# GpSimd's products with C in a selective scan: both halves in one instruction

## The chip, the cores and the metric

The kernel runs on one core of a Trainium2 chip. The metric is the device time of one execution in microseconds, as the median of several runs. The core has TensorE (PE), VectorE (DVE), ScalarE (ACT), GpSimd (POOL) and SyncE (SP), which here issues all DMAs.

## The reference

The model is a small hybrid network over a batch of 4 images of 128 channels and 56 x 56 positions. Its first layer is a selective scan over the image in four directions, and the change is there:

```python
def step(hst, inp):
    d_l, dbu_l, b_l, c_l = inp
    hst = jnp.exp(d_l[..., None] * A) * hst + dbu_l[..., None] * b_l[:, :, None, :]
    y = jnp.einsum('bkdn,bkn->bkd', hst, c_l)
    return (hst, y)
```

The scan has 256 inner channels (two halves of 128), k = 4 directions, 16 states per channel and 3136 positions. For each state n the decay exp(delta A) and the input (delta u) B give a first-order recurrence along the positions. y is the sum over the 16 states of h times C. A message-passing convolution, an attention over similarities, expert layers and a channel attention follow; the change leaves them alone.

## The kernel before

`scan_stage` is run four times, once per image, in a loop. It walks through 256 steps s: four chunks c of 784 positions, in each four directions k, in each the 16 states n. A quarter q is one chunk and direction, 16 steps. A step computes one state for both halves of the channels, 128 partitions by 784 columns per half, and every engine has its own program of these steps; only semaphores order them against each other.

SP loads, for each step, two rows (B and C of the state, 784 numbers each) broadcast to all partitions into a ring of four (L697). The load of step s waits until step s-4 has been used: `b_ready` from ScalarE and `g1_ready` from GpSimd (L694, L695). In the same queue stands the load of delta and delta u of the next quarter (`load_pair`, L688), issued behind the rows of n = 4.

ScalarE makes the decays by an exponential (L742 for half 0, into PSUM, L748 for half 1) and copies B into PSUM (L754). In every third step (`on_vector`: s mod 3 = 2) it also copies B for half 0 (L738).

GpSimd makes the injection of half 0, delta u times B (`inject`, L712), two steps ahead and into a ring of three, except for the steps that are `on_vector`, where VectorE does it (L788). GpSimd then multiplies the states h of each half by C (L720 for half 0, L726 for half 1) into the ring g of four.

VectorE runs the recurrence of half 0 (L801), the injection of half 1 (L806) and the recurrence of half 1 (L815), in this order, with h in a ring of three. At n = 1 and n = 2 of a quarter it adds the finished sums of the quarter before into y (`add_sums`, L778): half 0 at n = 1, half 1 at n = 2, each between L806 and L815. After the last step both adds stand at the end.

TensorE sums g over the 16 states in PSUM by multiplying with the identity (L828 for half 0, L834 for half 1, each as 512 and 272 columns); it waits for g of each half by its own semaphore. At n = 0 it waits until VectorE has taken the previous sums.

GpSimd's order in a step s is: wait for the state of half 0, g of half 0, the injection of step s+2, wait for the state of half 1, g of half 1.

Of the kernel before, what the change touches and what calls it, by code (L numbers as in the profile page):

```python
# [5 lines left out]
ALU = mybir.AluOpType  # L6
# [5 lines left out]
P = 128  # L12
# [6 lines left out]
CH = L // NCH  # L19
# [611 lines left out]
def scan_stage(nc, y, bc, dd, w):  # L631

    ROWS, AHEAD, GROWN, HIDDEN, PRODS = 4, 3, 3, 3, 4
    BOTH = 3
    STEPS = NCH * 4 * NST
    with ExitStack() as ctx:
        sb, ps, sem = opened(nc, ctx, "sc")
        rows = sb("rows", [P, ROWS, 2, CH])
# [4 lines left out]
        h = sb("h", [P, HIDDEN, 2, CH])  # L643
        g = sb("g", [P, PRODS, 2, CH])
# [6 lines left out]
        a0_ready, a1_ready, b_ready, saved = sem("a0_ready"), sem("a1_ready"), sem("b_ready"), sem("saved")  # L651
        b0_ready, dbu0_made = sem("b0_ready"), sem("dbu0_made")
        dbu0_ready, dbu1_ready, h0_ready, h1_ready = sem("dbu0_ready"), sem("dbu1_ready"), sem("h0_ready"), sem("h1_ready")
        g0_ready, g1_ready, summed0, summed1 = sem("g0_ready"), sem("g1_ready"), sem("summed0"), sem("summed1")
        y_added0, y_added1 = sem("y_added0"), sem("y_added1")

        def where(s):
# [20 lines left out]
        with nc.Block() as block:  # L678
            @block.sync
            def _(sync):  # L680
                def load_pair(q):
                    k, cc = spot(q)
                    if q >= 2:
                        sync.wait_ge(dbu1_ready, (q - 1) * NST)
                        sync.wait_ge(dbu0_ready, injected_before((q - 1) * NST))
                        sync.wait_ge(a1_ready, (q - 1) * NST)
                        sync.wait_ge(a0_ready, (q - 1) * NST)
                    sync.dma_start(pair[:, q % 2, :, :, :], dd[k, cc]).then_inc(pair_loaded[q % 2], 16)  # L688

                load_pair(0)  # L690
                for s in range(STEPS):
                    q, c, k, n = where(s)
                    if s >= ROWS:
                        sync.wait_ge(b_ready, s - ROWS + 1)  # L694
                        sync.wait_ge(g1_ready, s - ROWS + 1)  # L695
                    k, cc = spot(q)
                    sync.dma_start(rows[:, s % ROWS, :, :].rearrange("p a l -> p (a l)"),  # L697
                                   bc[k, cc, n:n + 1].rearrange("n a l -> n (a l)").to_broadcast([P, 2 * CH])).then_inc(rows_loaded[s % ROWS], 16)
                    if n == ROWS and q + 1 < NCH * 4:
                        load_pair(q + 1)  # L700

            @block.gpsimd
            def _(pool):
                def inject(s):
                    q, c, k, n = where(s)
                    pool.wait_ge(rows_loaded[s % ROWS], 16 * (s // ROWS + 1))
                    if n == 0:
                        pool.wait_ge(pair_loaded[q % 2], 16 * (q // 2 + 1))
                    i = injected_before(s)
                    if i >= AHEAD:  # L710
                        pool.wait_ge(h0_ready, (i - AHEAD) // (BOTH - 1) * BOTH + (i - AHEAD) % (BOTH - 1) + 1)
                    pool.tensor_tensor(dbu[:, i % AHEAD, :], pair_at(s, 0, 1), rows[:, s % ROWS, 0, :], ALU.mult).then_inc(dbu0_ready, 1)  # L712

                inject(0)
                inject(1)
                for s in range(STEPS):
                    pool.wait_ge(h0_ready, s + 1)
                    if s >= PRODS:
                        pool.wait_ge(summed0, s - PRODS + 1)
                    pool.tensor_tensor(g[:, s % PRODS, 0, :], h[:, s % HIDDEN, 0, :], rows[:, s % ROWS, 1, :], ALU.mult).then_inc(g0_ready, 1)  # L720
                    if s + 2 < STEPS and not on_vector(s + 2):
                        inject(s + 2)
                    pool.wait_ge(h1_ready, s + 1)
                    if s >= PRODS:
                        pool.wait_ge(summed1, s - PRODS + 1)
                    pool.tensor_tensor(g[:, s % PRODS, 1, :], h[:, s % HIDDEN, 1, :], rows[:, s % ROWS, 1, :], ALU.mult).then_inc(g1_ready, 1)  # L726

            @block.scalar
            def _(act):
# [40 lines left out]
            @block.vector  # L770
            def _(dve):
                def add_sums(half, q):
                    k, cc = spot(q)
                    dve.wait_ge(summed1 if half else summed0, (q + 1) * NST)
                    v = spatial_view(y[:, half, :], k, cc)
                    if q >= 1:
                        dve.wait_ge(y_added1 if half else y_added0, q)
                    dve.tensor_tensor(v, v, ps_y[:, half, 0:CH].rearrange("p (a b) -> p a b", b=HW), ALU.add)\  # L778
                        .then_inc(y_added1 if half else y_added0, 1)

                for s in range(STEPS):
                    q, c, k, n = where(s)
                    order = slice(None, None, 1 if k < 2 else -1)
                    if on_vector(s):
                        dve.wait_ge(b0_ready, made_before(s) + 1)
                        if n == 0:
                            dve.wait_ge(pair_loaded[q % 2], 16 * (q // 2 + 1))
                        dve.tensor_tensor(ps_a[:, 0:CH], pair_at(s, 0, 1), ps_a[:, 0:CH], ALU.mult).then_inc(dbu0_made, 1)  # L788
                        dve.wait_ge(dbu0_made, made_before(s) + 1)
                        decay, input_ = a_first[:, made_before(s) % 2, order], ps_a[:, 0:CH][:, order]  # L790
                    else:
                        dve.wait_ge(dbu0_ready, injected_before(s) + 1)
                        decay, input_ = ps_a[:, 0:CH][:, order], dbu[:, injected_before(s) % AHEAD, order]
                    dve.wait_ge(a0_ready, s + 1)
                    if s >= HIDDEN:
                        dve.wait_ge(g0_ready, s - HIDDEN + 1)
                    if c >= 1:
                        dve.wait_ge(saved, s - 4 * NST + 1)
                    if s >= HIDDEN:
                        dve.wait_ge(saved, min(s - HIDDEN + 1, (NCH - 1) * 4 * NST))  # L800
                    dve.tensor_tensor_scan(h[:, s % HIDDEN, 0, order], decay, input_,  # L801
                                           state[:, k, n, 0:1] if c else 0.0, ALU.mult, ALU.add).then_inc(h0_ready, 1)
                    dve.wait_ge(b_ready, s + 1)
                    if n == 0:
                        dve.wait_ge(pair_loaded[q % 2], 16 * (q // 2 + 1))
                    dve.tensor_tensor(ps_b[:, 0:CH], pair_at(s, 1, 1), ps_b[:, 0:CH], ALU.mult).then_inc(dbu1_ready, 1)  # L806
                    if q >= 1 and n == 1:
                        add_sums(0, q - 1)
                    if q >= 1 and n == 2:
                        add_sums(1, q - 1)  # L810
                    dve.wait_ge(a1_ready, s + 1)
                    dve.wait_ge(dbu1_ready, s + 1)
                    if s >= HIDDEN:
                        dve.wait_ge(g1_ready, s - HIDDEN + 1)
                    dve.tensor_tensor_scan(h[:, s % HIDDEN, 1, order], a[:, s % GROWN, order], ps_b[:, 0:CH][:, order],  # L815
                                           state[:, k, n, 1:2] if c else 0.0, ALU.mult, ALU.add).then_inc(h1_ready, 1)
                add_sums(0, NCH * 4 - 1)
                add_sums(1, NCH * 4 - 1)

            @block.tensor  # L820
            def _(pe):
                for s in range(STEPS):
                    q, c, k, n = where(s)
                    pe.wait_ge(g0_ready, s + 1)
                    if n == 0 and q >= 1:
                        pe.wait_ge(y_added0, q)
                    for lo, hi in ((0, 512), (512, CH)):
                        m = pe.matmul(ps_y[:, 0, lo:hi], w["ident"][:, :], g[:, s % PRODS, 0, lo:hi], start=(n == 0), stop=(n == NST - 1))  # L828
                    m.then_inc(summed0, 1)
                    pe.wait_ge(g1_ready, s + 1)  # L830
                    if n == 0 and q >= 1:
                        pe.wait_ge(y_added1, q)
                    for lo, hi in ((0, 512), (512, CH)):
                        m = pe.matmul(ps_y[:, 1, lo:hi], w["ident"][:, :], g[:, s % PRODS, 1, lo:hi], start=(n == 0), stop=(n == NST - 1))  # L834
                    m.then_inc(summed1, 1)
# [1037 lines left out]
```

## Time and profile before

| | us |
|---|---|
| median of 3 runs | 12889.56 (12885.74 to 12897.25) |
| the profiled execution, its own time | 12893.82 |
| its span, first to last instruction | 12892.2 |
| TensorE busy | 9153.5 (71%) |
| VectorE busy | 9181.4 (71%) |
| ScalarE busy | 5316.3 (41%) |
| GpSimd busy | 7014.2 (54%) |
| first and last instruction on a state, L801 and L726 | 296.6 to 6514.3 |
| mean granted TensorE clock | 0.808 |

Busy times are summed over the whole span. The four scans lie in the first half of it, each some 1280 us long with other stages between them, so a share of the span says little about them. The rows below are from stretches inside the scans.

### The profile page before, as it was taken

To read this page: it belongs to the slowest core of one execution; us is meant where nothing else is said; L and a number is where in the kernel's file an instruction comes from. 1 tells how busy PE (TensorE), PEld (TensorE's weight loads), DVE (VectorE), ACT (ScalarE), POOL (GpSimd) and SP (SyncE) were. 2 spreads that over 40 slices of the span, in tenths; PEclk is the share of its full clock that TensorE was granted. 3 is DMA by queue.
4 is the path that set the end of the run, shared out by engine and by line. 5 is a ranking of instruction groups with operands and counts; after the bars stand their busy time and mean duration, and the time that the engine had idled before them with its cause. 6 is when DMAs were issued, how large, how long until landed. Compare 5 with 4: busy or idle time off the path is not lost. (4 is left out here: it accounts for less than half of the span.)

```text
span 12892.2 us, 112606 instructions
## 1 busy us (share of the span) xinstructions
PE 9153.5 (71%) x30176; PEld 5396.4 (42%) x30176; DVE 9181.4 (71%) x9297; ACT 5316.3 (41%) x8680; POOL 7014.2 (54%) x3984
## 2 busy tenths in 40 slices
PE   5766666676666766667769998989898984535345
PEld 2333333333323333233349997555555572212122
DVE  6999869999689996899951111546363626797878
ACT  3655535555355553555510002646464611121211
POOL 4999849999399993899920000010101006383754
PEclk6888868888688887788889998989898965656566
DMA  3444425444254442444410000000000030000000
GB/s 123 185 180 180 150 95 190 182 180 167 80 192 180 181 175 77 184 181 180 181 65 0 0 0 25 0 13 0 13 0 13 0 106 17 13 0 13 1 12 5
DMA packets 211018, 1140.91 MB, mean 88 GB/s; under 512 B 23673, under 2 KB 31809, under 8 KB 198186
## 3 DMA queue, kind: packets, MB, share of 16 engines
q1 hardware_dynamic: 210602, 1136.40, 23.8%
q8 instruction: 135, 2.21, 0.1%
q14 instruction: 281, 2.30, 0.1%
HBM read 998.23 MB, written 138.08 MB: 88 GB/s over the span
## 5 line engine op out<-in xcount | busy, mean ns | idle before, releaser
L834 PE MATMUL sc_ps_y<-sc_g,ident 128*128 128x512 f32 (+1 forms) x4096 | 1819.2, 572 | 1132.2 <-POOL sc_g L726 945.0
L828 PE MATMUL sc_ps_y<-sc_g,ident 128*128 128x512 f32 (+1 forms) x4096 | 1878.3, 588 | 575.2 <-POOL sc_g L720 322.7
L726 POOL TENSOR_TENSOR sc_g<-sc_h,sc_rows 128x784 f32<-128x784 f32 x1024 | 1894.0, 1850 | 113.0 <-DVE sc_h L815 94.7
L720 POOL TENSOR_TENSOR sc_g<-sc_h,sc_rows 128x784 f32<-128x784 f32 x1024 | 1902.6, 1858 | 38.4 <-DVE sc_h L801 29.8
L834 PEld LDWEIGHTS sc_ps_y<-sc_g,ident 128*128 128x128 f32 x4096 | 788.2, 208 | 2086.6 <-POOL sc_g L726 1271.8
L828 PEld LDWEIGHTS sc_ps_y<-sc_g,ident 128*128 128x128 f32 x4096 | 862.0, 224 | 1546.6 <-issue 843.6
L815 DVE TENSOR_TENSOR_SCAN sc_h<-sc_a,sc_state,sc_ps_b 128x784 f32<-128x784 f32 x768 | 1417.7, 1846 | 63.7 <-issue 3.6
L712 POOL TENSOR_TENSOR sc_dbu<-sc_pair,sc_rows 128x784 f32<-128x784 f32 x684 | 1273.4, 1862 | 72.3 <-DMA sc_rows<-scan_rows 72.3
L754 ACT COPY sc_ps_b<-sc_rows 128x784 f32<-128x784 f32 x1024 | 836.5, 817 | 953.2 <-DVE sc_h L815 948.8
L427 PE MATMUL sp_sums<-maps,w_scnn 128*128 x7920 | 1209.1, 322 | 8.6 <-DVE sp_mark L434 8.6
L427 PEld LDWEIGHTS sp_sums<-maps,w_scnn 128*128 128x128 f32 x7920 | 1208.1, 200 | 9.3 <-issue 9.3
L742 ACT ACTIVATE sc_ps_a<-sc_pair,w_A 128x784 f32<-128x784 f32 x684 | 627.9, 918 | 1010.0 <-DVE sc_h L801 870.8
L806 DVE TENSOR_TENSOR sc_ps_b<-sc_pair,sc_ps_b 128x784 f32<-128x784 f32 x1024 | 979.5, 957 | 0.0
L748 ACT ACTIVATE sc_a<-sc_pair,w_A 128x784 f32<-128x784 f32 x1024 | 955.3, 933 | 0.0
L801 DVE TENSOR_TENSOR_SCAN sc_h<-sc_ps_a,sc_state,sc_dbu 128x784 f32<-128x784 f32 x512 | 934.2, 1825 | 0.0
L439 DVE SCALAR_TENSOR_TENSOR maps<-sp_sums,maps 128x112 f32 x440 | 181.2, 412 | 1030.7 <-PE sp_sums L427 1030.7
L207 POOL TENSOR_TENSOR lna_diag<-ident,lna_rstd 112x448 f32<-112x448 f32 x28 | 25.9, 934 | 1569.2 <-DVE lna_rstd L231 1569.1
L1034 PE MATMUL rb_score<-xn_parts,rb_key 128*112 128x448 f32 x2352 | 729.9, 421 | 62.1 <-ACT rb_prob L1056 54.3
L1384 PE MATMUL ca_ps_t<-ident,ca_head_out 112*128 112x112 f32 x112 | 50.2, 449 | 955.4 <-DVE ca_head_out L1447 955.4
L1027 PE MATMUL rb_acc<-rb_prob,rb_val 112*128 112x448 f32 x1568 | 708.1, 541 | 0.0
L1086 DVE TENSOR_TENSOR rb_prob<-rb_prob,inv_row 112x448 f32<-112x448 f32 x784 | 490.0, 625 | 287.4 <-ACT rb_prob L1056 283.7
L1020 POOL COPY rb_val<-xt 112x128 f32 (+1 forms) x112 | 51.4, 459 | 1068.6 <-PE rb_acc L1027 1068.6
(297 smaller groups left out, 16604.2 us busy)
## 6 DMA issues: line engine op xcount, KB each, us to landing
sc_rows<-scan_rows SPq DMA_DIRECT2D x1024, 784.0 KB, 4.0
scan_steps<-pr_pair SPq DMA_DIRECT2D x128, 784.0 KB, 3.2
sc_pair<-scan_steps SPq DMA_DIRECT2D x64, 1568.0 KB, 7.8
ex_up<-in_w SPq DMA_DIRECT2D x16, 1024.0 KB, 5.0
ex_down<-in_w SPq DMA_DIRECT2D x16, 1024.0 KB, 5.3
xb<-in_x SPq DMA_DIRECT2D x8, 1568.0 KB, 6.7
scan_rows<-pr_xd SPq DMA_DIRECT2D x16, 392.0 KB, 5.7
x_after_layer<-so_res SPq DMA_DIRECT2D x28, 224.0 KB, 1.9
```

The lines of the kernel that those rows point to most:

```text
L427: m = pe.matmul(sums[:, g, 0:2 * HW], wdir[:, t, :], line(g, place(i, 0), t), start=(t == 0), stop=(t == 8))
L712: pool.tensor_tensor(dbu[:, i % AHEAD, :], pair_at(s, 0, 1), rows[:, s % ROWS, 0, :], ALU.mult).then_inc(dbu0_ready, 1)
L720: pool.tensor_tensor(g[:, s % PRODS, 0, :], h[:, s % HIDDEN, 0, :], rows[:, s % ROWS, 1, :], ALU.mult).then_inc(g0_ready, 1)
L726: pool.tensor_tensor(g[:, s % PRODS, 1, :], h[:, s % HIDDEN, 1, :], rows[:, s % ROWS, 1, :], ALU.mult).then_inc(g1_ready, 1)
L748: act.activation(a[:, s % GROWN, :], pair_at(s, 1, 0), ACT.Exp, scale=w["A"][:, k, 1, n:n + 1]).then_inc(a1_ready, 1)
L754: act.copy(ps_b[:, 0:CH], rows[:, s % ROWS, 0, :]).then_inc(b_ready, 1)
L801: dve.tensor_tensor_scan(h[:, s % HIDDEN, 0, order], decay, input_, state[:, k, n, 0:1] if c else 0.0, ALU.mult, ALU.add).then_inc(h0_read ...
L806: dve.tensor_tensor(ps_b[:, 0:CH], pair_at(s, 1, 1), ps_b[:, 0:CH], ALU.mult).then_inc(dbu1_ready, 1)
L815: dve.tensor_tensor_scan(h[:, s % HIDDEN, 1, order], a[:, s % GROWN, order], ps_b[:, 0:CH][:, order], state[:, k, n, 1:2] if c else 0.0, A ...
L828: m = pe.matmul(ps_y[:, 0, lo:hi], w["ident"][:, :], g[:, s % PRODS, 0, lo:hi], start=(n == 0), stop=(n == NST - 1))
L834: m = pe.matmul(ps_y[:, 1, lo:hi], w["ident"][:, :], g[:, s % PRODS, 1, lo:hi], start=(n == 0), stop=(n == NST - 1))
L1034: m = pe.matmul(score[0:BT, 0:SUB], key[:, r, a, :], xn[:, b, cut(c)], start=(n == 0), stop=(n == 2))
```

## The change

GpSimd's two multiplications of a step become one, over 2 x 784 columns; the row of C is read twice by a broadcast over the middle dimension. It waits for the states of both halves. The injection of step s+2 moves ahead of it. One semaphore `g_ready` stands for `g0_ready` and `g1_ready` everywhere: for SP's row loads, for VectorE's waits before it overwrites a state, and for TensorE's two halves. GpSimd waits only for `summed1` before it overwrites g.

```diff
@@ sync
                     if s >= ROWS:
                         sync.wait_ge(b_ready, s - ROWS + 1)
-                        sync.wait_ge(g1_ready, s - ROWS + 1)
+                        sync.wait_ge(g_ready, s - ROWS + 1)
@@ gpsimd
                 for s in range(STEPS):
-                    pool.wait_ge(h0_ready, s + 1)
-                    if s >= PRODS:
-                        pool.wait_ge(summed0, s - PRODS + 1)
-                    pool.tensor_tensor(g[:, s % PRODS, 0, :], h[:, s % HIDDEN, 0, :], rows[:, s % ROWS, 1, :], ALU.mult).then_inc(g0_ready, 1)
                     if s + 2 < STEPS and not on_vector(s + 2):
                         inject(s + 2)
+                    pool.wait_ge(h0_ready, s + 1)
                     pool.wait_ge(h1_ready, s + 1)
                     if s >= PRODS:
                         pool.wait_ge(summed1, s - PRODS + 1)
-                    pool.tensor_tensor(g[:, s % PRODS, 1, :], h[:, s % HIDDEN, 1, :], rows[:, s % ROWS, 1, :], ALU.mult).then_inc(g1_ready, 1)
+                    pool.tensor_tensor(g[:, s % PRODS, :, :], h[:, s % HIDDEN, :, :],
+                                       rows[:, s % ROWS, 1, :].unsqueeze(1).broadcast_to([P, 2, CH]), ALU.mult).then_inc(g_ready, 1)
@@ vector
                     if s >= HIDDEN:
-                        dve.wait_ge(g0_ready, s - HIDDEN + 1)
+                        dve.wait_ge(g_ready, s - HIDDEN + 1)
...
                     if s >= HIDDEN:
-                        dve.wait_ge(g1_ready, s - HIDDEN + 1)
+                        dve.wait_ge(g_ready, s - HIDDEN + 1)
@@ tensor
-                    pe.wait_ge(g0_ready, s + 1)
+                    pe.wait_ge(g_ready, s + 1)
...
-                    pe.wait_ge(g1_ready, s + 1)
+                    pe.wait_ge(g_ready, s + 1)
```

## Rows read from the trace of the kernel before

**Rows 1.** Page, VectorE's slices; then busy us by stretch, first quarter of scan 1.

```profile
DVE  6999869999689996899951111546363626797878
...
core 0: us, PE busy (x) PEld busy (x) DVE busy (x) ACT busy (x) POOL busy (x), PEclk, DMA share, GB/s
296.00:606.00 310.00, 217.87 (x500) 100.59 (x500) 303.46 (x219) 189.48 (x276) 306.12 (x171) 0.87 0.50 187
```

**Rows 2.** Groups of VectorE, 290 to 6540 us: busy, mean ns, idle before and releaser.

```profile
L815 DVE TENSOR_TENSOR_SCAN sc_h<-sc_a,sc_state,sc_ps_b 128x784 f32<-128x784 f32 x768 | 1417.7, 1846 | 63.7 <-issue 3.6
...
L815 DVE TENSOR_TENSOR_SCAN sc_h<-sc_a,sc_ps_b 128x784 f32<-128x784 f32 x256 | 457.2, 1786 | 21.0
...
L778 DVE TENSOR_TENSOR y<-y,sc_ps_y 128x784 f32<-128x784 f32 x128 | 165.0, 1289 | 8.0 <-PE sc_ps_y L834 4.6 <-PE sc_ps_y L828 3.4
```

**Rows 3.** Waits, 290 to 6540 us: total us, times, longest.

```profile
DVE sc_h L801 <- POOL sc_dbu L712: 91.2, 4, 22.9
...
POOL sc_dbu L712 <- DMA sc_rows<-scan_rows: 72.3, 10, 17.7
```

**Rows 4.** Timeline of VectorE in chunk 1: start, duration, instruction.

```profile
999.57 1.82 DVE L801 TENSOR_TENSOR_SCAN sc_h<-sc_ps_a,sc_state,sc_dbu 128x784 f32<-128x784 f32 x1
...
1014.23 1.82 DVE L801 TENSOR_TENSOR_SCAN sc_h<-sc_ps_a,sc_state,sc_dbu 128x784 f32<-128x784 f32 x1
...
1016.84 0.96 DVE L778 TENSOR_TENSOR y<-y,sc_ps_y 128x784 f32<-128x784 f32 x1
```

**Rows 5.** Timeline of VectorE in chunk 0, three steps apart.

```profile
301.04 1.77 DVE L801 TENSOR_TENSOR_SCAN sc_h<-sc_ps_a,sc_dbu 128x784 f32<-128x784 f32 x1
...
315.37 1.76 DVE L801 TENSOR_TENSOR_SCAN sc_h<-sc_ps_a,sc_dbu 128x784 f32<-128x784 f32 x1
```

**Rows 6.** Timeline of GpSimd in chunk 0, eight instructions apart, without idle between.

```profile
303.00 1.86 POOL L720 TENSOR_TENSOR sc_g<-sc_h,sc_rows 128x784 f32<-128x784 f32 x1
...
317.41 1.87 POOL L720 TENSOR_TENSOR sc_g<-sc_h,sc_rows 128x784 f32<-128x784 f32 x1
```

**Rows 7.** GpSimd's other multiplications: ns min/median/max of L1473; timeline row of L1464.

```profile
L1473 POOL TENSOR_TENSOR ca_mixed<-ca_score,ca_qkv x112: 4505/4510/6547, 10756.5 to 12727.3; 112x2048 f32<-112x2048 f32 x112
...
10752.07 0.40 POOL L1464 TENSOR_TENSOR ca_low<-ca_qkv,ca_kmin 112x128 f32<-112x128 f32 x1
```

**Rows 8.** Timeline: g of half 1 ended as L720 began, then SP's issue.

```profile
1087.17 1.86 POOL L720 TENSOR_TENSOR sc_g<-sc_h,sc_rows 128x784 f32<-128x784 f32 x1
...
1087.30 9.48 SPq L697 DMA_DIRECT2D sc_rows<-scan_rows  x3
```

**Rows 9.** Page, DMA issues; row loads at 286.5, and 452 to 530 us; timeline.

```profile
sc_rows<-scan_rows SPq DMA_DIRECT2D x1024, 784.0 KB, 4.0
...
sc_pair<-scan_steps SPq DMA_DIRECT2D x64, 1568.0 KB, 7.8
...
L697 SPq DMA_DIRECT2D sc_rows<-scan_rows x1: 427/427/427, 286.7 to 286.7; - x1
DMA to landing us min/median/max: 7.9/7.9/7.9
...
DMA to landing us min/median/max: 3.8/3.9/6.1
...
294.70 1.84 POOL L712 TENSOR_TENSOR sc_dbu<-sc_pair,sc_rows 128x784 f32<-128x784 f32 x1 [17.42 <-DMA sc_rows<-scan_rows]
```

**Rows 10.** Timeline: last scan of a quarter, and the first add behind it.

```profile
1408.29 1.85 DVE L815 TENSOR_TENSOR_SCAN sc_h<-sc_a,sc_state,sc_ps_b 128x784 f32<-128x784 f32 x1
...
1418.23 1.61 DVE L778 TENSOR_TENSOR y<-y,sc_ps_y 128x784 f32<-128x784 f32 x1
```

**Rows 11.** Timeline: TensorE's last sum of scan 4, at full clock.

```profile
6516.24 1.58 PE L834 MATMUL sc_ps_y<-sc_g,ident 128*128 128x512 f32 x4 [1.17 <-POOL sc_g L726]
```

**Rows 12.** Timeline: one half's sum at the lower clock.

```profile
1119.30 2.98 PE L834 MATMUL sc_ps_y<-sc_g,ident 128*128 128x512 f32 x4 [2.04 <-POOL sc_g L726]
```

**Rows 13.** Timeline: last g of half 1 in scan 4, and the last add.

```profile
6514.35 1.84 POOL L726 TENSOR_TENSOR sc_g<-sc_h,sc_rows 128x784 f32<-128x784 f32 x1 [0.91 <-DVE sc_h L815]
...
6517.86 1.59 DVE L778 TENSOR_TENSOR y<-y,sc_ps_y 128x784 f32<-128x784 f32 x1 [1.15 <-PE sc_ps_y L834]
```

More of the change, by code:

```diff
@@ L653, in scan_stage @@
         dbu0_ready, dbu1_ready, h0_ready, h1_ready = sem("dbu0_ready"), sem("dbu1_ready"), sem("h0_ready"), sem("h1_ready")
-        g0_ready, g1_ready, summed0, summed1 = sem("g0_ready"), sem("g1_ready"), sem("summed0"), sem("summed1")
+        g_ready, summed0, summed1 = sem("g_ready"), sem("summed0"), sem("summed1")
         y_added0, y_added1 = sem("y_added0"), sem("y_added1")
```

## Prediction, made before the changed kernel was run

> **What bounds the kernel now.** I began with the page's slices and the busy time by stretch [rows 1]: the four scans show as the slices in which VectorE stands at 9, and in the first scan's first 310 us VectorE is busy for 303.5 us, GpSimd for 306.1. Busy shares so close do not say who leads, so the second view was VectorE's groups over the stretch that holds all four scans, with the idle time before each [rows 2]. The reader is to see that VectorE hardly waits. The second scan L815 has 63.7 + 21.0 us of idle over 1024 steps, 83 ns each, put down to no other engine: its input is VectorE's own product just before. The one wait for GpSimd is 91.2 us in four pieces, the first injection of each scan, itself behind the first rows [rows 3]. The adds into y wait 8.0 us in eight pieces, all at the scans' ends.
>
> The timeline gives the cadence. From chunk 1 on, three steps take 1014.23 - 999.57 = 14.66 us on VectorE [rows 4]: two of 4.55 and one of 5.55, which has the extra product L788. In chunk 0 the scans have a constant start and three steps take 315.37 - 301.04 = 14.33 us [rows 5]. GpSimd's eight instructions for three steps run back to back in 317.41 - 303.00 = 14.41 us [rows 6], 1.80 us each from start to start. So VectorE sets the pace, GpSimd is 2% under it, and GpSimd's extra slack is the two adds into y per sixteen steps, on VectorE alone (0.96 or 1.61 us each) [rows 4, 10].
>
> I call steps A, B, C for s mod 3 = 0, 1, 2. C makes its injection on VectorE; injections for A and B steps are GpSimd's.
>
> **The merged instruction.** It removes 2 x 1.80 = 3.60 us of GpSimd per step and adds one of 1568 columns. The nearest row is L1473: 2048 columns, a multiply with a broadcast operand, median 4.51 us [rows 7]; less the 0.05 by which recorded ends overlap the next start, 4.46. The slope from 784 columns is (4.46 - 1.80)/1264 = 2.10 ns a column, the fixed part 0.15 us; L1464 with 128 columns at 0.40 us allows no more than that. So 1.80 + 784 x 0.0021 = 3.45 us. Its bounds are 3.60 (nothing saved; a middle-stride operand could even cost more) and 3.40 (L1464's whole 0.40 as the fixed part, no overlap). I take 3.45, as L1473 is the nearest in form. GpSimd's own work for three steps falls from 14.41 to 3 x 3.45 + 2 x 1.81 = 13.97 us. The 0.15 us x 1024 = 154 us saved are on an engine nobody waits for: worth nothing to the end. The lost instruction's wait does not move VectorE's 83 ns either.
>
> A rule against this price: the trace's L1473 reads runs of only 16 columns and stays at 4.51 us. The Trainium skill ("GPSIMD Engine Reference", section 7, Performance pitfalls for Q7 kernels) says that each separate read command costs about 102 cycles that don't overlap. If the second half were read by commands of its own, that would be some 0.09 us each as an estimate from that page, 3.54 to 3.62 us in place of 3.45; L1473's time, with 128 runs, speaks against it.
>
> **What becomes later.** g of half 0 used to be ready during the second scan; now both halves start at the end of that scan. Four readers of this must be followed.
>
> (a) The state buffers. The scan of step s+3 waits for g(s). It starts some 9.1 us after step s's end, and g ends 3.5 to 5 us after it: hidden.
>
> (b) The row loads, which share SP's queue with the pair loads. SP issues rows of step s+4 when g(s) is done. The issue follows the end by 0.13 us [rows 8], landing takes 4.0 us median [rows 9], and GpSimd starts 0.1 us after landing (issue 286.7, 7.9 to landing, start 294.70) [rows 9]: 4.23 us. Before, between g1(s) and the injection of s+4 lay at least g0, g1, g0: 5.4 us, so the load was always hidden. Now the injection of s+2 stands ahead of g(s). Between g(C) and the next A-injection only one g is left, 3.45 us; 4.23 us don't fit. So when GpSimd runs without waiting, its loop over three steps is 4.23 + 1.81 + 3.45 + 1.81 + 3.45 = 14.75 us, not 13.97. For B-injections g, an injection (5.26 us) cover the load, and C's row goes to ScalarE with several us to spare. 14.75 against VectorE's 14.66: GpSimd drifts back 0.1 us per three steps from chunk 1 on, and 14.75 - 14.33 = 0.42 in chunk 0. In 16 steps (5.33 cycles) that is 0.5 and 2.2 us. The pair load, 7.8 us, behind the row load of n = 4 [rows 9] makes the following rows land at 5 to 6 us; I add 0.7 us per 16 steps (half of the up to 1.5 over the median, as one such row in three is exposed fully). The adds give back 1.9 or 3.2 us per 16 steps. The drift thus stays bounded and below the 4 us after which a scan would lack its injection.
>
> (c) The adds into y. The first add at n = 1 needs TensorE's sum of half 0 of the last step before. From the end of the last step's second scan it comes 8.1 us later at a C start (1418.23 - 1410.14) and at a B start, 7.1 at an A start, where no extra product lies between [rows 10]. g of that step ends 3.45 plus a lag: with the injection ahead, 3.45 for an A step, 4.5 for B, 4.3 for C. TensorE adds 0.05 + 1.58 us for the half at full clock [rows 11], 2.98 when its clock is down [rows 12]; the granted clock in the scan is 0.87 [rows 1], so about three in ten are slow. Slack at full clock without drift: A start 7.1 - 5.9 = 1.2; B start 8.1 - 5.1 = 3.0; C start 8.1 - 6.1 = 2.0. From chunk 1 on, drift beyond GpSimd's first 0.6 us of spare is 0.6: no stall at full clock, and at slow clock 0.8, 0, 0, plus up to 0.4 where the pair load fell badly: a mean of 0.2 per boundary over both clocks. Eleven boundaries x 4 scans x 0.2 = 9 us. In chunk 0 the drift is 2.4: stalls of 0, 0.4 to 0.8, 1.2 and 0 at its four boundaries (B, C, A, B starts), 2.0 in all at full clock, 7.0 at slow; weighted 3.5 us, x 4 scans = 14 us. Behind the waiting add stand the second scan of that step and with it ScalarE's next copy, so a stall here moves everything.
>
> (d) The end of each scan. Now GpSimd starts half 1 at 6514.35, TensorE sums it by 6517.82, and the last add ends 6519.45; half 0's add lies under it [rows 11, 13]. After, g ends at 6514.35 + 3.5 = 17.86, half 0 is summed at 19.5, half 1 at 21.0, the first add runs 19.5 to 21.1, the second to 22.7. That is 3.25 us per scan, 13 us in all (with a slow TensorE clock 22).
>
> The start of a scan doesn't change: the same two injections stand first, and step 2 is a C step.
>
> Sum: 13 + 14 + 9 = 36 us over the profiled execution's 12893.8, 12930. That execution (span 12892.2 plus 1.6 around it) is 4.3 above the median 12889.6, so 12926 against the median.
>
> **Rivals.** (1) The cover holds: the row load is hidden after all or the drift never reaches an add. In its favour, the adds wait only at the ends now and the drift is a difference of a tenth of a us between sums. Then only (d) is left: +13 (8 to 25), 12903, within 0.2%. (2) GpSimd becomes the bound: the merged instruction saves nothing, or costs more. At 3.60 the loop is 15.04; at 3.71 (both recorded durations in full) 15.26, so 81.4 + 0.7 us per 16 steps against VectorE's 79 in chunk 0 and 80.7 later: 3.1 x 16 + 1.3 x 48 = 112, plus 13, about 13015. It decides from 3.60 up, where the sum is already some +90. Against it: L1473. (3) Faster: only if VectorE's 83 ns before L815 were due to the wait on g1. All of it gone is 85 us, less 13: 12818. Against it: half the idle stands in steps where that wait was satisfied long before. (4) The change doesn't do what it says (the broadcast is split into two instructions again): order (b) to (d) with g at 3.60, as (2), +90.
>
> **How the numbers follow.** Forecast (+20 to +70) 0.56; rival 1 0.28; rivals 2 and 4 0.12; rival 3 0.04. A measurement of this kernel can tell about 0.2%, 26 us, from no change. Of the forecast's chance a fifth lies below 26 us. Slower 0.45 + 0.12 = 0.57, same 0.11 + 0.28 = 0.39, faster 0.04. The range leaves out rival 3 and the far half of rival 2 and of rival 1's low end: 12893 to 12990.
>
> **What would show it.** L726's successor at 3.45 us, 1024 times (right) or over 3.6 (rival 2). GpSimd's wait for row loads, now 72.3 us and nearly all at the starts, should rise by a few hundred us, about one 0.7 us wait per three steps, in front of A-injections; if it doesn't, (b) is wrong. The adds L778 should show idle of some 25 to 45 us for TensorE instead of 8.0, more of it in chunk 0; the tail 5.2 us after the last scan should become 8.4. VectorE's L801 should wait for nothing new. The prediction is wrong if L801 waits for g or injections, or if TensorE's granted clock falls with its longer pauses so that it runs late at every boundary.

## Result: 0.5% slower, and the profile after

The changed kernel takes 12949.13 us (median of 5 runs, 12942.78 to 12968.79) against 12886.91 for the kernel before (median of 5, 12879.27 to 12897.25): ratio 1.0051, interval 1.0036 to 1.0066, or +62 us. The forecast was +36 us, with a range from +3 to +100. The profiled executions differ by less: spans of 12892.2 and 12947.5 us, +55.3. Taken from the first scan instruction of each of the four scans to the end of its last add, the scans take 5118.3 us before and 5177.0 now, +58.7; everything outside them takes 3.4 us less (7773.9 and 7770.5).

The page of the changed kernel: the busy times, and two of its costliest groups, both of GpSimd. L723 is the merged product and L712 the injection; the last column is the engine's idle time before them and what ended it.

```profile
span 12947.5 us, 110586 instructions
PE 9136.1 (71%) x30176; PEld 5500.2 (42%) x30176; DVE 9184.0 (71%) x9297; ACT 5314.3 (41%) x8680; POOL 6865.6 (53%) x2960
...
L723 POOL TENSOR_TENSOR sc_g<-sc_h,sc_rows 128x1568 f32<-128x1568 f32 x1024 | 3586.4, 3513 | 108.2 <-issue 74.5
...
L712 POOL TENSOR_TENSOR sc_dbu<-sc_pair,sc_rows 128x784 f32<-128x784 f32 x684 | 1269.7, 1856 | 318.7 <-DMA sc_rows<-scan_rows 303.3
```

GpSimd has lost 1024 instructions and 149 us of busy time. It now sits idle for 303 us until rows have landed, where it was 72 [rows 3].

VectorE's groups and its waits over the four scans, the lines that answer to [rows 2] and [rows 3]. L776 is the add into y, L799 and L813 are the scans.

```profile
L813 DVE TENSOR_TENSOR_SCAN sc_h<-sc_a,sc_state,sc_ps_b 128x784 f32<-128x784 f32 x768 | 1417.7, 1846 | 63.7 <-issue 3.6
...
L813 DVE TENSOR_TENSOR_SCAN sc_h<-sc_a,sc_ps_b 128x784 f32<-128x784 f32 x256 | 457.3, 1786 | 21.0
...
L776 DVE TENSOR_TENSOR y<-y,sc_ps_y 128x784 f32<-128x784 f32 x128 | 165.1, 1293 | 59.9 <-PE sc_ps_y L826 59.7
...
DVE sc_h L799 <- POOL sc_dbu L712: 94.6, 11, 23.1
...
POOL sc_dbu L712 <- DMA sc_rows<-scan_rows: 303.3, 310, 17.9
```

VectorE's own work is unchanged. Its idle before the adds rose from 8.0 to 59.9 us, and before the first scan of a step from 91.2 to 94.8. That is 51.9 + 3.6 = 55.5 us. Of the 58.7 us by which the scans are longer, 2.9 more are overlap that VectorE loses at its new waits: without a wait it starts an instruction some 0.09 us before the recorded end of the one before. The idle before the adds is waiting for TensorE's sum of half 0 (L826), in 27 pieces. The timeline of VectorE gives each of them: four of 5.30 us at the scans' ends (21.2), eight of 2.1 to 3.7 us at the second and third boundary of chunk 0 (24.9), fifteen smaller ones later (13.6).

The loop through the row load, GpSimd's timeline in chunk 0 (start, duration, instruction, idle before it):

```profile
514.76 1.88 POOL L712 TENSOR_TENSOR sc_dbu<-sc_pair,sc_rows 128x784 f32<-128x784 f32 x1 [0.67 <-DMA sc_rows<-scan_rows]
516.61 3.49 POOL L723 TENSOR_TENSOR sc_g<-sc_h,sc_rows 128x1568 f32<-128x1568 f32 x1
520.07 1.84 POOL L712 TENSOR_TENSOR sc_dbu<-sc_pair,sc_rows 128x784 f32<-128x784 f32 x1
521.87 6.97 POOL L723 TENSOR_TENSOR sc_g<-sc_h,sc_rows 128x1568 f32<-128x1568 f32 x2
529.58 1.84 POOL L712 TENSOR_TENSOR sc_dbu<-sc_pair,sc_rows 128x784 f32<-128x784 f32 x1 [0.73 <-DMA sc_rows<-scan_rows]
531.38 3.51 POOL L723 TENSOR_TENSOR sc_g<-sc_h,sc_rows 128x1568 f32<-128x1568 f32 x1
```

The pattern of three steps is: an injection that waits 0.7 us for its row, a product, an injection, two products. From 514.76 to 529.58 are 14.82 us, while VectorE's own cadence there is 14.33 [rows 5]. From 516.61 to 520.07, 3.46 us, is the price of a merged product.

Where it reaches VectorE, the third boundary of that chunk, in order of time (E is the end of a quarter's last scan, here 531.09 + 1.79 = 532.88):

```profile
531.09 1.79 DVE L813 TENSOR_TENSOR_SCAN sc_h<-sc_a,sc_ps_b 128x784 f32<-128x784 f32 x1
...
536.66 6.97 POOL L723 TENSOR_TENSOR sc_g<-sc_h,sc_rows 128x1568 f32<-128x1568 f32 x2
...
540.23 2.98 PE L826 MATMUL sc_ps_y<-sc_g,ident 128*128 128x512 f32 x4 [2.39 <-POOL sc_g L723]
...
543.24 0.97 DVE L776 TENSOR_TENSOR y<-y,sc_ps_y 128x784 f32<-128x784 f32 x1 [3.38 <-PE sc_ps_y L826]
```

The last product of the quarter starts 3.8 us after E, TensorE then sums half 0 at its lower clock (2.98 us, not 1.58), and the add comes 3.38 us late. Everything behind it on VectorE moves by that.

### The profile page after: what moved, and what is told of

The parts are those of the page before. It is cut to its first block and busy times, and to the rows that moved or that the text cites. A ratio compares the mean times of both kernels' runs of the same rounds, so it can differ in the third digit from the quotient of the medians.

```text
span 12947.5 us, 110586 instructions
## 1 busy us (share of the span) xinstructions
PE 9136.1 (71%) x30176; PEld 5500.2 (42%) x30176; DVE 9184.0 (71%) x9297; ACT 5314.3 (41%) x8680; POOL 6865.6 (53%) x2960
## 5 line engine op out<-in xcount | busy, mean ns | idle before, releaser
L723 POOL TENSOR_TENSOR sc_g<-sc_h,sc_rows 128x1568 f32<-128x1568 f32 x1024 | 3586.4, 3513 | 108.2 <-issue 74.5
L826 PE MATMUL sc_ps_y<-sc_g,ident 128*128 128x512 f32 (+1 forms) x4096 | 1970.7, 612 | 1606.5 <-POOL sc_g L723 1597.1
L826 PEld LDWEIGHTS sc_ps_y<-sc_g,ident 128*128 128x128 f32 x4096 | 839.0, 223 | 2646.0 <-POOL sc_g L723 1993.5
L832 PE MATMUL sc_ps_y<-sc_g,ident 128*128 128x512 f32 (+1 forms) x4096 | 1800.2, 568 | 171.1 <-DVE y L776 158.9
L813 DVE TENSOR_TENSOR_SCAN sc_h<-sc_a,sc_state,sc_ps_b 128x784 f32<-128x784 f32 x768 | 1417.7, 1846 | 63.7 <-issue 3.6
L712 POOL TENSOR_TENSOR sc_dbu<-sc_pair,sc_rows 128x784 f32<-128x784 f32 x684 | 1269.7, 1856 | 318.7 <-DMA sc_rows<-scan_rows 303.3
L832 PEld LDWEIGHTS sc_ps_y<-sc_g,ident 128*128 128x128 f32 x4096 | 918.6, 226 | 938.5 <-issue 736.5
L799 DVE TENSOR_TENSOR_SCAN sc_h<-sc_ps_a,sc_state,sc_dbu 128x784 f32<-128x784 f32 x512 | 934.2, 1825 | 0.0
L1032 PEld LDWEIGHTS rb_score<-xn_parts,rb_key 128*112 128x112 f32 x2352 | 376.6, 187 | 577.2 <-ACT rb_prob L1054 522.2
```

The source lines that it names most:

```text
L723: pool.tensor_tensor(g[:, s % PRODS, :, :], h[:, s % HIDDEN, :, :], rows[:, s % ROWS, 1, :].unsqueeze(1).broadcast_to([P, 2, CH]), ALU.mul ...
L1032: m = pe.matmul(score[0:BT, 0:SUB], key[:, r, a, :], xn[:, b, cut(c)], start=(n == 0), stop=(n == 2))
```

## The experiments

Each run was timed together with the kernel before on the same chip; the figures are ratios to it. Three chips were used, on which the kernel before takes 12899 to 12905 us, so only ratios and differences are compared. A second measure is the length of the four scans in each profile, against the 5118.3 us of the kernel before. The part outside the scans is the same code in all of them, and its length goes from 7762 to 7799 us between the profiles, so the length of the scans tells small differences that a whole span does not. It is one execution of each kernel.

**A fifth row buffer.** If the row load is in GpSimd's loop, one more buffer takes it out. The second line only keeps the pair load where it was, behind the rows of n = 4.

```diff
-    ROWS, AHEAD, GROWN, HIDDEN, PRODS = 4, 3, 3, 3, 4
+    ROWS, AHEAD, GROWN, HIDDEN, PRODS = 5, 3, 3, 3, 4
...
-                    if n == ROWS and q + 1 < NCH * 4:
+                    if n == 4 and q + 1 < NCH * 4:
```

> The changed kernel with a fifth buffer in the ring of rows, so that the load of step s+4 waits for g(s-1), not g(s). Theory 1 (the row load has come into GpSimd's loop, 14.8 us for three steps): with the load hidden the loop is 13.97 us, GpSimd's wait for rows falls from 303 us to the 70 to 80 of the scans' starts, the adds into y wait only at the ends (21 us) and at few boundaries (under 5 us), and the kernel is 13 to 20 us over the kernel before, about 40 under the changed one. Theory 2 (the adds wait because half 0's product now ends some 1.7 us later than before, drift or not): the adds keep 55 to 60 us of idle and the kernel stays 50 to 60 us over the one before.

Measured: 12906.5 against 12904.9 us, ratio 1.0006 (0.9997 to 1.0015). VectorE's idle before the adds and GpSimd's wait for rows in this kernel, and one slow sum of half 0 at a boundary:

```profile
L776 DVE TENSOR_TENSOR y<-y,sc_ps_y 128x784 f32<-128x784 f32 x128 | 164.7, 1289 | 21.2 <-PE sc_ps_y L826 21.2
...
POOL sc_dbu L712 <- DMA sc_rows<-scan_rows: 71.7, 8, 17.6
...
1174.42 2.98 PE L826 MATMUL sc_ps_y<-sc_g,ident 128*128 128x512 f32 x4 [2.38 <-POOL sc_g L723]
```

The adds wait only four times, 5.3 us each, at the ends. Every wait inside a scan is gone with the loop, also at the boundary where half 0 took 2.98 us. By the idle, what is left over the kernel before is 13.2 us, and the scans are 12.6 us longer; the interval of the times (-4 to +19) holds that. Theory 2, by which the late half alone is enough, is out.

**Two instructions in the changed order.** The order, waits and row loads of the changed kernel with the price of the old products. Both products count up the same semaphore, so every wait on it is for twice the number.

```diff
-                    pool.tensor_tensor(g[:, s % PRODS, :, :], h[:, s % HIDDEN, :, :],
-                                       rows[:, s % ROWS, 1, :].unsqueeze(1).broadcast_to([P, 2, CH]), ALU.mult).then_inc(g_ready, 1)
+                    for half in range(2):
+                        pool.tensor_tensor(g[:, s % PRODS, half, :], h[:, s % HIDDEN, half, :], rows[:, s % ROWS, 1, :], ALU.mult).then_inc(g_ready, 1)
```

> The changed kernel's order and waits, but the products of the two halves are two instructions of 784 columns again, back to back at the end of the step. Theory 1: the loop is 4.23 + 1.81 + 3.60 + 1.81 + 3.60 = 15.05 us for three steps; the drift exceeds what the adds give back, the adds wait 90 to 130 us, and the kernel is 85 to 130 us over the one before. Theory 2 (only the late start matters): 0.15 us later per boundary, 60 to 70 us over. If the merged instruction itself cost something, this kernel would be faster than the changed one.

Measured: 13010.8 against 12904.9, ratio 1.0080 (1.0066 to 1.0093), +106. The adds wait 93.3 us in 42 pieces:

```profile
DVE y L776 <- PE sc_ps_y L826: 93.0, 42, 5.4
```

So the cost of the change is in the order, not in the merged instruction. Merging takes 0.14 us off a step of GpSimd, and in this order that is worth some 40 us: 37 by the ratios, 44 by the medians, 38.7 by the length of the scans (97.4 against 58.7 over the kernel before).

**The last step split.** In the last step of a scan the halves are two instructions again, each as soon as its state is there; TensorE's half 1 waits for one count more.

```diff
+                    if s == STEPS - 1:
+                        pool.wait_ge(h0_ready, s + 1)
+                        pool.wait_ge(summed1, s - PRODS + 1)
+                        pool.tensor_tensor(g[:, s % PRODS, 0, :], h[:, s % HIDDEN, 0, :], rows[:, s % ROWS, 1, :], ALU.mult).then_inc(g_ready, 1)
+                        pool.wait_ge(h1_ready, s + 1)
+                        pool.tensor_tensor(g[:, s % PRODS, 1, :], h[:, s % HIDDEN, 1, :], rows[:, s % ROWS, 1, :], ALU.mult).then_inc(g_ready, 1)
+                        continue
...
-                    pe.wait_ge(g_ready, s + 1)
+                    pe.wait_ge(g_ready, s + 1 + (s == STEPS - 1))
```

> The changed kernel, but in the last step of each scan the halves are two instructions as before, each started as soon as its state is there. Both theories: the end after the last scan is 5.2 us again and not 8.5, so 13 us less than the changed kernel, 40 to 50 over the one before; the adds' idle falls from 60 to 47 us. If the time after the scan was covered by the stage behind it, nothing changes.

Measured: 12922.7 against 12904.9, ratio 1.0016 (1.0007 to 1.0025), +18 to +21 (interval +9 to +32): less than either theory gave. The idle before the adds is 38.0 us, not 47, and the scans are 31.7 us longer than before the change. The end of scan 4:

```profile
6537.96 3.51 POOL L730 TENSOR_TENSOR sc_g<-sc_h,sc_rows 128x1568 f32<-128x1568 f32 x1 [1.32 <-issue]
...
6540.53 1.85 DVE L820 TENSOR_TENSOR_SCAN sc_h<-sc_a,sc_state,sc_ps_b 128x784 f32<-128x784 f32 x1
6541.44 1.84 POOL L722 TENSOR_TENSOR sc_g<-sc_h,sc_rows 128x784 f32<-128x784 f32 x1
...
6545.78 3.10 DVE L783 TENSOR_TENSOR y<-y,sc_ps_y 128x784 f32<-128x784 f32 x2 [3.40 <-PE sc_ps_y L833]
```

The split gives back only 5.30 - 3.40 = 1.9 us a scan, 7.6 in all: half 0's product now queues behind the merged product of the step before, up to 6541.44. The other 14 us of the difference in idle are waits inside the scans, where this kernel does nothing new: 38.5 us there in the changed kernel, 24.4 here. At the second and third boundaries of chunk 0 the eight waits fell from 24.9 to 17.2 us. In the changed kernel most of these places met TensorE at its lower clock (listed below, under the adds); here seven of the eight halves took 1.58 us (as at 2192.51), with waits of 1.7 to 2.4, and one took 2.98 (at 5503.24), with 3.31. The shorter halves are 6.6 of the 7.7 us. At the later boundaries the waits fell from 13.6 to 7.2 us; there most of the halves waited for were slow in both kernels, and what made the difference is not known.

```profile
2192.51 1.58 PE L833 MATMUL sc_ps_y<-sc_g,ident 128*128 128x512 f32 x4 [0.95 <-POOL sc_g L730]
...
5503.24 2.98 PE L833 MATMUL sc_ps_y<-sc_g,ident 128*128 128x512 f32 x4 [2.40 <-POOL sc_g L730]
```

So the same order loses 24 us inside its scans in one execution and 38 in another. Whether the execution, the chip or the edit makes the difference was not tried.

**Control: the kernel before with five row buffers**, the same edit as for the run with five, and nothing else.

> The kernel before with the fifth row buffer alone, as a control for the run with five in the changed kernel. Both theories: its loads were hidden, so within 5 us of the kernel before. If it is 20 us or more faster, the fifth buffer works by something else than the loop.

Measured: ratio 0.9993 (0.9984 to 1.0002), VectorE's idle before the adds is 7.9 us, before L801 90.7, and the scans are as long as before to 0.4 us. The fifth buffer does nothing where the load was hidden.

**Five buffers and the split together**, the two edits above.

> The changed kernel with the fifth row buffer and the last step of each scan in two instructions. Theory 1 (the loss is the loop through the row load, and the end of each scan, nothing else): both terms are gone, VectorE's idle at the adds is 8 us as before the change, and the kernel is within 8 us of the kernel before. If something else of the merged instruction costs (port, clock, semaphore), it stays 10 us or more over.

Measured: 12898.0 against 12899.4, ratio 1.0005 (0.9996 to 1.0014). The adds wait 13.7 us, 6 more than before the change, as the split gives back only part, and the scans are 6.0 us longer. The merged instruction has no further cost that these runs can tell.

**The injection behind the product**, with four buffers.

```diff
-                    if s + 2 < STEPS and not on_vector(s + 2):
-                        inject(s + 2)
                     pool.wait_ge(h0_ready, s + 1)
...
                                        rows[:, s % ROWS, 1, :].unsqueeze(1).broadcast_to([P, 2, CH]), ALU.mult).then_inc(g_ready, 1)
+                    if s + 2 < STEPS and not on_vector(s + 2):
+                        inject(s + 2)
```

> The changed kernel with the injection of s+2 behind the product of step s instead of ahead of it. The row load is then hidden behind two products (6.9 us), so a theory by which only the row load matters gives 13 to 20 us over the kernel before. Theory 1 with VectorE's times: the injection for a B step ends 3.47 + 1.81 + 0.1 = 5.4 us after the C step's end, and its scan is due 4.56 us after it, so L799 waits 0.8 us for GpSimd once in three steps, 220 to 280 us in all over the kernel before.

Measured: 13236.6 against 12899.4, ratio 1.0263 (1.0247 to 1.0279), +337. GpSimd waits for rows only at the starts (73.0 us), and VectorE waits for GpSimd once in three steps:

```profile
1000.38 1.85 DVE L799 TENSOR_TENSOR_SCAN sc_h<-sc_ps_a,sc_state,sc_dbu 128x784 f32<-128x784 f32 x1 [0.90 <-POOL sc_dbu L712]
...
DVE sc_h L799 <- POOL sc_dbu L712: 363.6, 320, 23.2
```

The mechanism is the expected one, the size is nearly 60 us over the top of what was expected (the scans are 341 us longer): the waits are 272 us over those of before, the ends 13; VectorE loses 34 us of overlap at the 316 new waits, and the scans of half 0 from chunk 1 on run 1.846 us in the mean for 1.825 (with chunk 0 some 15 us in all). This is what putting the injection ahead of the merged product avoids: with both states awaited in one place and four row buffers, either the row or the injection comes late.

**The adds one step later.** The changed kernel with four buffers; only the adds move.

```diff
-                    if q >= 1 and n == 1:
+                    if q >= 1 and n == 2:
                         add_sums(0, q - 1)
-                    if q >= 1 and n == 2:
+                    if q >= 1 and n == 3:
                         add_sums(1, q - 1)
```

> The changed kernel with four row buffers, as it is, but the adds into y one step later (n = 2 and n = 3). GpSimd's loop through the row load stays, so its wait for rows stays at 240 to 300 us. Theory 1 (VectorE loses time only where an add meets a late sum, and the late sums are a drift of up to 3 us plus a TensorE half at the lower clock): the adds have 4.6 us more, wait only at the ends (21 us), and the kernel is 13 to 25 us over the one before, 35 to 45 under the changed one. Theory 2 (GpSimd's loop of 14.8 us bounds chunk 0 itself, the adds only show it): the wait moves to L799 or elsewhere and the kernel stays 45 to 60 us over.

Measured: 12925.9 against 12898.8, ratio 1.0018 (1.0008 to 1.0027), +23 to +27.

```profile
POOL sc_dbu L712 <- DMA sc_rows<-scan_rows: 228.4, 248, 17.6
...
DVE sc_h L799 <- POOL sc_dbu L712: 96.7, 20, 22.8
...
DVE y L776 <- PE sc_ps_y L826: 21.2, 4, 5.3
```

GpSimd still waits for rows, the loop is still there, and the adds no longer meet it. Only 5.5 us of the wait moved to the scans' injections. The scans are 21.9 us longer than before the change, 13.2 of them at the ends. So the loop by itself costs VectorE little; it costs where a consumer has less room than the drift, which is the time by which GpSimd has fallen behind VectorE.

**What GpSimd's slack is worth.** VectorE makes every fourth injection of half 0 (`BOTH = 4`), so that 84 products leave it; on top of five buffers and the split:

> As the run with five row buffers and split last step, and VectorE makes half 0's injection in every fourth step instead of every third: 84 products of 0.99 us from start to start go from VectorE to GpSimd, which has 0.42 to 0.7 us of slack for three steps there. Theory 1: VectorE 83 us shorter; GpSimd takes 3.47 + 0.75 x 1.81 = 4.83 us a step against VectorE's 4.80 plus 0.15 for the adds (4.69 plus 0.15 in chunk 0), so the adds wait up to 15 us in chunk 0: 65 to 83 us under the kernel before. If GpSimd's slack isn't real, the gain is under 40 us.

Measured: 12832.3 against 12899.4, ratio 0.9952 (0.9939 to 0.9964), -67 by the medians, -62 by the ratio; the scans are 64.3 us shorter. The adds wait 29.2 us. That is at the small end of the expected gain. The same single edit in the kernel before:

> The kernel before with every fourth step's injection on VectorE, and nothing else. Theory 1: VectorE 83 us shorter, but GpSimd with two products needs 3.60 + 1.36 = 4.96 us a step, above VectorE's 4.95 with the adds (4.85 in chunk 0): GpSimd becomes the bound, some 30 us come back in chunk 0 and 10 to 20 later, so 30 to 45 us under the kernel before. If it equals the merged kernel with the same setting, merging has bought nothing.

Measured: 12888.4 against 12899.4, ratio 0.9987 (0.9978 to 0.9995), -11 to -17. GpSimd's two products sit idle for 0.0 us there, and VectorE waits for it:

```profile
DVE sc_h L801 <- POOL sc_dbu L712: 150.0, 117, 23.5
```

That is 59 us of waits more than before, where 40 to 50 were expected, and 13 us of lost overlap at them. Most of the gain of 83 us is taken back by GpSimd; the scans are 9.9 us shorter. The two kernels with this setting differ in more than the merge: this one has four row buffers, and GpSimd waits for rows 17 us longer than in the kernel before (89.4 for 72.3). The kernel before with five buffers and this setting was not run, so up to 17 of the 54 us between the two may belong to the fifth buffer.

With the adds one step later as well:

> As the run with five row buffers, split last step and every fourth injection on VectorE, with the adds one step later. There the adds waited 29 us, 14 of them at the ends. Theory 1: the other 15 us go, so 75 to 85 us under the kernel before. If it stays at 62 to 67, the adds' waits were not on the path.

Measured: 12820.4 against 12898.8, ratio 0.9944 (0.9930 to 0.9959), -72 to -78; the adds wait 9.5 us. This is the fastest kernel of the study. The intervals don't tell it from the one without the later adds; the scans do, being 85.8 us shorter than before the change against 64.3. Of the 29 us of waits there, the ends were 2.4 us a scan, 9.5 in all and not the 14 of the expectation, so that 20 went.

And with every fifth injection:

> The same with every fifth injection on VectorE. VectorE loses another 52 products, 51 us; GpSimd then needs 3.47 + 0.8 x 1.81 = 4.92 us a step, above VectorE's 4.90 with its adds (4.79 in chunk 0). Theory 1: GpSimd becomes the bound, 34 us come back in chunk 0 and some 15 later, VectorE's scans wait for injections by 30 to 60 us, and the kernel is 75 to 100 us under the one before. If GpSimd were still hidden, it would be 125 us under.

Measured: 12837.4 against 12898.8, ratio 0.9953 (0.9941 to 0.9966), -61: less than expected. VectorE waits 133.8 us for injections in 84 pieces (91.2 before the change) and 23.4 at the adds, all four at the ends, where GpSimd is behind by then. GpSimd has become the bound, as expected: its products sit idle for 2.2 us in all, and the waits for injections are 42.6 us over those of before, within the 30 to 60 that I gave. What I left out is that GpSimd is then behind at each scan's end (23.4 us for 9.5 with every fourth injection), and the overlap that VectorE loses at the new waits (7.6 us). By the length of the scans, 67.3 us shorter than before the change, this kernel is 18.5 us behind the one with every fourth.

## Why the prediction was right, and where its sizes were off

**The bound and the worth of the saved work.** Right. VectorE's work is the same to 2.6 us, and 149 us less work on GpSimd gained nothing. With work moved onto GpSimd the kernel with the merge, five buffers and the split is 62 to 67 us under the kernel before, the one with none of the three 11 to 17. How the 54 us between their scans divide was not run apart. The waits for rows bound the fifth buffer's share by some 17 of them, and the split can act only at the scans' ends, where both kernels wait 9 to 10 us; so most of it is argued, and not shown alone, to be the merge.

**The price of the merged product.** Predicted 3.45 us from start to start, measured 3.46, as L1473 had given [rows 7]. The rule of the Trainium skill ("GPSIMD Engine Reference", section 7) on separate read commands would, by the estimate from its figure, have made it 3.54 to 3.62; the trace shows no such cost for a half-wise broadcast. The lower bound of 3.40 does not follow from the terms given for it, but nothing else was built on it.

**The row load in the loop (b).** Right in place and size: predicted 14.75 us for three steps, measured 14.82 and, from 529.58 to the next waiting injection at 544.36, 14.78. GpSimd's wait for rows went to 303 us in 310 pieces. The run with five buffers shows that all waits of the adds inside the scans hang on it.

**The adds into y (c).** Right in place, too small: 23 us predicted, 24.9 + 13.6 = 38.5 measured. For chunk 0 I had 14 us and it is 24.9. Two terms of it were mis-sized. The first is the drift at a boundary, which I had put at 2.4 us for each of the four. At the second boundary of the first scan the last scan of the quarter ends at 447.88 + 1.79 = 449.67 and its product starts at 454.54, 4.9 us later, where my sum had 1.05 (the injection ahead of a B step's product) + 2.4 = 3.5; at the third it is 3.8 against 0.85 + 2.4 = 3.3.

```profile
447.88 1.79 DVE L813 TENSOR_TENSOR_SCAN sc_h<-sc_a,sc_ps_b 128x784 f32<-128x784 f32 x1
...
454.54 3.49 POOL L723 TENSOR_TENSOR sc_g<-sc_h,sc_rows 128x1568 f32<-128x1568 f32 x1
```

At the first boundary it is only 1.5 us against 2.4, and behind the next two adds the product is 0.8 us after the scan's end, so little is carried over. What brings the second quarter to 4.9 is the row behind the pair load, for which the sum had 0.7 us a quarter. The pair load was issued at 383.03 and took 7.9 us to land, the row issued at 387.80 took 5.7, and GpSimd waited 2.42 us for it, where the loop's next waits are 0.7.

```profile
383.03 0.32 SPq L688 DMA_DIRECT2D sc_pair<-scan_steps  x1
...
393.62 1.85 POOL L712 TENSOR_TENSOR sc_dbu<-sc_pair,sc_rows 128x784 f32<-128x784 f32 x1 [2.42 <-DMA sc_rows<-scan_rows]
```

In the other three scans the same wait is 2.40, 1.78 and 2.41 us. So the drift does not stay below the edge, as (b) had said: in that quarter it reaches the point at which scans wait for their injections. The second term is TensorE's clock. I weighted the slow half with three in ten, from the mean granted clock of 0.87 (0.86 now). In front of the eight waiting adds of chunk 0 half 0 took 2.98 us four times, then 2.86, 2.51, 1.74 and 1.58. These boundaries come behind a pause of TensorE of 2.4 to 3.2 us in seven cases of eight, and the 1.58 behind one of 0.73. Such a pause does not bring the lower clock by itself: in the split run four of these halves took 1.58 us behind pauses of 3.0 to 3.3. Why six of eight were slow in the one execution and one of eight in the other stays open; a share of three in ten was right for neither.

For the later chunks I had 9 us and it is 13.6. Both terms are seen there too: nine of the fifteen halves took 2.94 to 2.98 us, and four of the waits, 5.5 us together, stand at the second boundary of chunk 3, where the product starts 3.4 to 4.7 us after E. In the first scan the row behind the pair load of that quarter again cost GpSimd 2.47 us (at 1364.50). The scans' waits for injections, which I had put at nothing, are 3.6 us more, 0.8 of it at the starts and 2.8 in seven pieces inside the scans. Waiting for injections was one of my signs that the prediction is wrong; it came, but small, at the edge of the drift, and not as a new bound.

**The ends of the scans (d).** Right. Predicted 3.25 us each, 13 in all. Before, the adds there waited 2.0 us per scan, now 5.30: 3.3 each, 13.2 in all. The end of scan 4, from the last scan's end at 6567.79 to the last add's at 6576.19, is the predicted 8.4 us.

```profile
6565.94 1.85 DVE L813 TENSOR_TENSOR_SCAN sc_h<-sc_a,sc_state,sc_ps_b 128x784 f32<-128x784 f32 x1
...
6573.09 3.10 DVE L776 TENSOR_TENSOR y<-y,sc_ps_y 128x784 f32<-128x784 f32 x2 [5.30 <-PE sc_ps_y L826]
```

**The rest.** The trace of one execution explains the 58.7 us of the scans: 55.5 of idle, less 0.8 that stands ahead of the scans, 2.9 of lost overlap and 1.0 of longer instructions. The medians differ by 62; the rest is within the spread of either kernel's runs (18 and 26 us). The forecast of 36 was short by the adds (38.5 for 23), the injections and the overlap; the 2 us that it had for slow halves at the first and fourth boundaries of chunk 0 did not come and cancelled a little of that.

**The rivals.** Rival 1, that the cover holds, is what five row buffers make true. Rival 2 needed a product of 3.60 us; the run with two instructions has exactly that and is 106 us over, where I had +90. Rival 3 is out: the 63.7 and 21.0 us before the second scan are the same to 0.1 us. Rival 4 is out: the page shows the merged product as 1024 instructions of 128x1568.

## What to carry to other kernels

When two instructions are merged, price what their early end released: here a row load lost 1.95 us of the 5.4 us that covered it and a sum came later, which cost more than the saved 0.15 us a step on an engine that was not the bound. Ask of each ring of buffers how many instructions of the waiting engine lie between its release and its next use, and compare their sum with the load's issue to landing; one buffer more is the cheap cure. And a saving on a hidden engine gained nothing here by itself, and something together with work moved onto that engine.

## What the hardware showed that I had not expected

GpSimd's recorded durations grow while it runs without a pause, though the work takes no longer. In the kernel before with every fourth injection on VectorE, the products stand at 1.96 us and still start 1.80 us apart; after one wait of 0.58 us the record is 1.84 again.

```profile
1003.49 1.96 POOL L720 TENSOR_TENSOR sc_g<-sc_h,sc_rows 128x784 f32<-128x784 f32 x1
1005.29 1.97 POOL L712 TENSOR_TENSOR sc_dbu<-sc_pair,sc_rows 128x784 f32<-128x784 f32 x1
...
1031.29 1.84 POOL L712 TENSOR_TENSOR sc_dbu<-sc_pair,sc_rows 128x784 f32<-128x784 f32 x1 [0.58 <-DMA sc_rows<-scan_rows]
```

In these rows the recorded end moves and the spacing of the starts does not, so the starts give the price and the durations do not. The Trainium skill ("GPSIMD Engine Reference", section 2.1, Instruction dispatch) says that a core of GpSimd goes on to the next instruction as soon as its own share of the last is done, without waiting for the others; the records agree with that, but no run here shows single cores.
